# A mixture of experts run as 64 steps in one block, with the gate spread over the steps and the weight splits beside the layer norm

## What was changed

The loop over rounds is unrolled into one block of 64 steps, with no barrier between them; `up` of the first expert of a chunk waits for that chunk's `cur` to be split. The gate of rounds 1 to 3 is computed per half (8 tiles of tokens), its matmuls after step 2 or 10 of the 16 steps of the round before it, its VectorE part spread over four steps, and its Exp on ScalarE two steps later. The last quarter of the hidden tile's high part is made on ScalarE, not VectorE. GpSimd makes the splits of W1 and W2 during the layer norm; the split of `cur` goes chunk by chunk into the steps of round 0. The residual add and the store go chunk by chunk as the last round finishes them. Other edits of the diff only rename counters, give the gate's slices, or drop the unused argument that picked stages; they are left out.

```diff
-        loaded, first_high, w2_high_done = sems(nc, "moe_loaded", "moe_first_high", "moe_w2_high")
+        loaded, w1_split, w2_split = sems(nc, "moe_loaded", "moe_w1_high", "moe_w2_high")
...
-        layer_norm(nc, k, "ln4", k.x, cur, part(1, 4), part(1, 3))
+        def split_weights(pool):
+            pool.wait_ge(loaded, 16 * len(loads))
+            pool.tensor_copy(w1_high[:, :, :], w1[:, :, :]).then_inc(w1_split, 1)
+            pool.tensor_copy(select[:, :, :], select32[:, :, :])
+            pool.wait_ge(w1_split, 1)
+            low_part(pool, w1_low[:, :, :], w1[:, :, :], w1_high[:, :, :])
+            pool.tensor_copy(w2_high[:, :, :, :], w2[:, :, :, :]).then_inc(w2_split, 1)
+            pool.wait_ge(w2_split, 1)
+            low_part(pool, w2_low[:, :, :, :], w2[:, :, :, :], w2_high[:, :, :, :])
+        layer_norm(nc, k, "ln4", k.x, cur, part(1, 4), part(1, 3), aside=split_weights)
+        PER_ROUND = CHUNKS * EXPERTS
+        STEPS = ROUNDS * PER_ROUND
+        GATES = 2 * ROUNDS
+        HALF_TILES = TILES // 2
+        BY_DVE = FF_TILES - 1
+        (logits, logits_read, shifted, exped, chain, parts, turned, rows_done, spread, copied, up_done, gelu_done, down_done,
+         weighted, added, cur_high_done, cur_split, high_done, high_last, low_done, low_last, finished, stored) = sems(
+            nc, *(f"moe_{n}" for n in (
+                "logits", "logits_read", "shifted", "exp", "gate_chain", "parts", "weights_turned", "rows", "spread",
+                "spread_copied", "up", "gelu", "down", "weighted", "added", "cur_high", "cur_split", "hidden_high",
+                "hidden_high_last", "hidden_low", "hidden_low_last", "finished", "stored")))
+        def place(n):
+            return n // PER_ROUND, n // EXPERTS % CHUNKS, n % EXPERTS
+        def gate_after(n):
+            g = n // 8 + 1
+            return g if n % 8 == 2 and 2 <= g < GATES else None
...
+            @block.sync
+            def _(sp):
+                for c in range(CHUNKS):
+                    sp.wait_ge(finished, c + 1)
+                    sp.dma_start(store[:, cols[c]], k.x[:, cols[c]]).then_inc(stored, 16)
+                sp.wait_ge(stored, 16 * CHUNKS)
...
         with nc.Block() as block:
-            @block.vector
-            def _(dve):
-                high_part(dve, cur_high[:, :], cur[:, :]).then_inc(first_high, 1)
-                dve.wait_ge(loaded, 16 * len(loads))
-                high_part(dve, w1_high[:, :, :], w1[:, :, :]).then_inc(first_high, 1)
-                dve.wait_ge(first_high, 2)
-                low_part(dve, cur_low[:, :], cur[:, :], cur_high[:, :])
-                low_part(dve, w1_low[:, :, :], w1[:, :, :], w1_high[:, :, :])
-            @block.gpsimd
-            def _(pool):
-                pool.wait_ge(loaded, 16 * len(loads))
-                pool.tensor_copy(select[:, :, :], select32[:, :, :])
-                pool.wait_ge(w2_high_done, 1)
-                pool.tensor_tensor(w2_low[:, :, :, :], w2[:, :, :, :], w2_high[:, :, :, :].bitcast(F32), ALU.subtract)
-            @block.scalar
-            def _(act):
-                act.wait_ge(loaded, 16 * len(loads))
-                act.activation(w2_high[:, :, :, :], w2[:, :, :, :], ACT.Copy).then_inc(w2_high_done, 1)
...
-        with (nc.Fori(0, ROUNDS) as r,
...
-                    c, e = n // EXPERTS, n % EXPERTS
+                    r, c, e = place(n)
+                    if e == 0:
+                        pe.wait_ge(cur_split, CHUNKS * r + c + 1)
...
+                def gate_logits(g, turns):
+                    r, half = g // 2, g % 2
+                    if r:
+                        pe.wait_ge(added, PER_ROUND * (r - 1) + 8 * (half + 1))
+                        pe.wait_ge(logits_read, g - 1)
+                        pe.wait_ge(rows_done, turns)
+                    for t in range(HALF_TILES * half, HALF_TILES * (half + 1)):
+                        last = pe.matmul(k.psum[:, 6, t * EXPERTS:(t + 1) * EXPERTS], cur[:, t * P:(t + 1) * P],
+                                         wg[:, r, :], start=True, stop=True)
+                    last.then_inc(logits, 1)
+                def turn_weights(q):
+                    pe.wait_ge(parts, W_PARTS * max(q // 2, 1))
+                    pe.wait_ge(logits_read, max(q // 2, 1))
...
                 up(0)
-                pe.wait_ge(gate_w, 2)
-                for t in range(TILES):
-                    last = pe.matmul(k.psum[:, 6, t * EXPERTS:(t + 1) * EXPERTS], cur[:, t * P:(t + 1) * P],
-                                     wg_r[:, :], start=True, stop=True)
-                last.then_inc(logits, 1)
-                for n in range(NSTEP):
-                    if n != 1 and n + 1 < NSTEP:
+                gate_logits(0, 0)
+                gate_logits(1, 0)
+                for n in range(STEPS):
...
+                    g = gate_after(n)
+                    if g:
+                        gate_logits(g, n // EXPERTS + 2)
...
+                def gate_exp(tiles, count):
+                    act.wait_ge(shifted, count)
+                    act.activation(ex[:, tiles, :], ex[:, tiles, :], ACT.Exp).then_inc(exped, 1)
+                for n in range(STEPS):
...
+                    if n >= 2:
+                        act.wait_ge(down_done, n - 1)
+                    act.wait_ge(gelu_done, FF_TILES * (n + 1))
+                    act.activation(hidden_high[:, n % 2, BY_DVE, :], hidden[:, n % 2, BY_DVE, :], ACT.Copy)\
+                       .then_inc(high_last, 1)
                     if n == 0:
-                        act.wait_ge(shifted, 1)
-                        act.activation(ex[:, :, :], ex[:, :, :], ACT.Exp).then_inc(exped, 1)
+                        gate_exp(slice(0, TILES), 1)
...
+                    g = gate_after(n - 2)
+                    if g:
+                        gate_exp(slice(HALF_TILES * (g % 2), HALF_TILES * (g % 2 + 1)), g)
...
-                pool.tensor_copy(wg_r[:, :], wg[:, r, :]).then_inc(gate_w, 1)
-                pool.tensor_copy(bg_r[:, :], bg[:, r, :]).then_inc(gate_w, 1)
...
-                        pool.wait_ge(high_done, FF_TILES * (n + 1))
+                for n in range(STEPS + 1):
+                    if n < STEPS:
+                        f = BY_DVE
+                        pool.wait_ge(high_last, n + 1)
...
-                    for f in range(FF_TILES):
+                    for f in range(BY_DVE):
                         dve.wait_ge(gelu_done, FF_TILES * i + f + 1)
                         high_part(dve, hidden_high[:, i % 2, f, :], hidden[:, i % 2, f, :]).then_inc(high_done, 1)
                         if f:
                             lower(i, f - 1)
+                    lower(i, BY_DVE - 1)
...
+                def split_cur(q, done):
+                    c = q % CHUNKS
+                    if done:
+                        dve.wait_ge(added, done)
...
+                def finish(c):
+                    dve.wait_ge(added, STEPS - PER_ROUND + EXPERTS * (c + 1))
+                    dve.scalar_tensor_tensor(k.x[:, cols[c]], cur[:, cols[c]], part(1, 5)(c * CHUNK // SEQ),
+                                             k.x[:, cols[c]], ALU.mult, ALU.add).then_inc(finished, 1)
...
+                def shift_logits(r, tiles, groups):
+                    n = tiles.stop - tiles.start
+                    dve.wait_ge(logits, groups)
+                    bias = bg[:, r, :].unsqueeze(1).broadcast_to([P, n, EXPERTS])
+                    at = slice(tiles.start * EXPERTS, tiles.stop * EXPERTS)
+                    dve.tensor_tensor(logit[:, tiles, :], k.psum[:, 6, at].rearrange("p (t e) -> p t e", e=EXPERTS),
+                                      bias, ALU.add).then_inc(logits_read, 1)
+                    dve.wait_ge(logits_read, max(groups - 1, 1))
...
+                split_cur(0, 0)
+                split_hidden(0)
+                everything = slice(0, TILES)
+                shift_logits(0, everything, 2)
+                for d in range(1, EXPERTS):
+                    rank_logits(everything, d)
+                keep_two(everything)
+                normalise(everything, 1)
+                split_parts(everything, 1)
+                for i in range(STEPS):
+                    if i + 1 < STEPS:
                         split_hidden(i + 1)
+                    g = gate_after(i - 3)
+                    if g:
+                        dve.wait_ge(turned, 2 * g - 2)
+                        split_parts(tiles_of(g), g)
                     weigh(i)
+                    if i + 1 < CHUNKS:
+                        split_cur(i + 1, 0)
                     if i % EXPERTS == 2 and i > EXPERTS:
-                        split_cur(i // EXPERTS - 1)
-                split_cur(CHUNKS - 1)
-        with nc.Block() as block:
-            @block.vector
-            def _(dve):
-                for c in range(CHUNKS):
-                    dve.scalar_tensor_tensor(k.x[:, cols[c]], cur[:, cols[c]], part(1, 5)(c * CHUNK // SEQ),
```

(123 more changed lines are left out.)

58 lines of the change are left out of this document (11 added, 47 removed).

## The computation

```python
# B, S, H, F, E, R, TOPK = 4, 256, 128, 512, 4, 4, 2 in the reference; 2048 tokens in all
cur = layer_norm(x) * (1 + scale) + shift
for r in range(R):                                   # four rounds, one after the other
    logits = cur @ Wg[r] + bg[r]
    vals, idx = jax.lax.top_k(logits, TOPK)
    w = jax.nn.softmax(vals, axis=-1)
    cw = jnp.sum(jax.nn.one_hot(idx, E) * w[..., None], axis=1)
    hmid = jax.nn.gelu(jnp.einsum('nh,ehf->enf', cur, W1) + b1[:, None, :])
    y = jnp.einsum('enf,efh->enh', hmid, W2) + b2[:, None, :]
    cur = cur + jnp.einsum('ne,enh->nh', cw, y)
x = x + gate * cur                                   # and x is the output
```

## Where the time went without the edit

| what | value |
|---|---|
| median of 3 runs | 1954.28 us (1953.3 to 1956.46) |
| the profiled execution | 1954.34 us, span 1952.6 us |
| PE, DVE, ACT, POOL busy over the span | 82%, 72%, 58%, 31% |
| stage D: first DMA issue at, end of span | 1482.1 us, 1952.6 us |
| stage D: layer norm ends, splits begin | 1501.8 us, 1502.1 us |
| window 1560 to 1580 us | PE 20.00 us busy, DVE 18.11, ACT 10.04, POOL 9.98; granted clock 1.00 |
| window 1631 to 1636 us | PE 5.00 us busy; granted clock 0.50 |
| window 1944.86 to 1952.6 us | DVE 2.74 us busy, then the store of x, issued at 1948.33 us |
| DMA after the loads of stage D are issued | busy until about 1490 us |

### Profiler output for the unedited kernel

One profiled execution on the slowest core, in us unless ns is written; L12 is line 12 of the kernel. 1 busy time (PEld: TensorE's weight loads), 2 busy tenths in 40 slices (PEclk: granted clock), 3 DMA queues, 4 the chain that ended last, 5 costly groups with the idle time before them and its releaser, 6 DMA issues. The chain is left out here.

```text
span 1952.6 us, 29634 instructions
## 1 busy us (share of the span) xinstructions
PE 1605.0 (82%) x11120; PEld 874.2 (45%) x11120; DVE 1407.1 (72%) x2091; ACT 1129.6 (58%) x2178; POOL 604.3 (31%) x494
## 2 busy tenths in 40 slices
PE   6279999997578885888771999999965998989997
PEld 4012222223356653566540233333324776767775
DVE  3499999992766456664443999999925787869787
ACT  3228888885466733667341477777742554545454
POOL 2550000001566424564002122222211353535354
PEclk8659999998699986899885799999987898989899
DMA  2410001001011100111004001110011000000000
GB/s 69 145 34 18 18 18 28 7 1 47 28 23 29 26 19 23 29 29 26 1 5 163 17 18 21 24 36 5 4 28 49 1 1 0 0 0 0 0 0 21
DMA packets 56776, 49.14 MB, mean 25 GB/s; under 512 B 37800, under 2 KB 41256, under 8 KB 56016
## 3 DMA queue, kind: packets, MB, share of 16 engines
q1 hardware_dynamic: 56016, 45.29, 8.8%
q10 hardware_dynamic: 576, 2.16, 0.3%
q0 software_dynamic: 64, 0.07, 0.0%
HBM read 24.34 MB, written 14.68 MB: 20 GB/s over the span
## 5 line engine op out<-in xcount | busy, mean ns | idle before, releaser
L811 ACT ACTIVATE att_probs<-psum 128x512 f32<-128x512 f32 x1024 | 535.2, 602 | 214.4 <-PE psum L739 213.7
L822 DVE TENSOR_REDUCE att_neg_max<-psum 128x1 f32<-128x1024 f32 x512 | 600.8, 1219 | 77.2 <-PE psum L710 71.4
L710 PE MATMUL psum<-att_k_op,att_q_op 48*128 48x512 bf16 x1024 | 350.9, 409 | 89.2 <-PEq L370 67.7
L739 PE MATMUL psum<-att_q_op,att_k_op 50*128 50x512 bf16 x1024 | 314.0, 387 | 19.2 <-ACT att_probs L811 19.0
L1831 ACT ACTIVATE moe_hidden<-psum,moe_b 128x512 f32<-128x512 f32 x256 | 168.9, 690 | 136.6 <-PE psum L76 116.1
L757 PE MATMUL psum<-att_probs,att_v 128*32 128x512 f32 (+2 forms) x1664 | 203.1, 558 | 2.9 <-ACT att_sums L803 2.8
L739 PEld LDWEIGHTS psum<-att_q_op,att_k_op 50*128 50x128 bf16 x1024 | 78.2, 94 | 250.8 <-ACT att_probs L811 187.6
L64 DVE CAST moe_hidden_high<-moe_hidden 128x512 fp32r<-128x512 f32 x256 | 149.0, 599 | 41.7 <-ACT moe_hidden L1831 41.7
L1860 POOL TENSOR_TENSOR moe_hidden_low<-moe_hidden,moe_hidden_high 128x512 fp32r<-128x512 f32 x64 | 107.0, 1672 | 203.3 <-DVE moe_hidden_high L64 203.3
L710 PEld LDWEIGHTS psum<-att_k_op,att_q_op 48*128 48x128 bf16 x1024 | 72.6, 95 | 213.7 <-DVE att_neg_max L822 120.7
L898 POOL TENSOR_TENSOR att_diag<-att_probs,att_triangle 128x512 f32<-128x512 f32 x64 | 81.4, 1272 | 269.0 <-PE psum L760 176.7
(11 more groups left out here) (235 smaller groups left out, 2857.7 us busy)
## 6 DMA issues: line engine op xcount, KB each, us to landing
wl_v_shift<-wl_v SPq DMA_DIRECT2D x62, 128.0 KB, 2.3
att_q_op<-qk_parts SPq DMA_DIRECT2D x32, 192.0 KB, 3.2
att_k_op<-qk_parts SPq DMA_DIRECT2D x32, 192.0 KB, 4.2
qk_parts<-rot_hi SPq DMA_DIRECT2D x12, 256.0 KB
qk_parts<-plain_hi SPq DMA_DIRECT2D x12, 256.0 KB
qk_parts<-rot_mid SPq DMA_DIRECT2D x8, 256.0 KB
qk_parts<-plain_mid SPq DMA_DIRECT2D x8, 256.0 KB
moe_w<-in_moe_w SPq DMA_DIRECT2D x2, 1024.0 KB, 6.2
```

Source lines behind the costliest of these rows:

```text
L710: mm = pe.matmul(buf[:, half * CHUNK:(half + 1) * CHUNK], q_op[it % RING][at_rows(p, MAX_ROW), j, t * P:(t + 1) * P], k_op[it % RING][at_r ...
L739: pe.matmul(st_bank[e % 3], k_op[it % RING][at_rows(p, MAX_ROW + 2), j, t * P:(t + 1) * P], q_op[it % RING][at_rows(p, MAX_ROW + 2), j, ha ...
L811: act.activation(probs[:, g % PB, h, :], st_bank[e % 3], ACT.Exp, scale=scale).then_inc(exp_done, 1)
L822: dve.tensor_reduce(neg[:, t, p, j:j + 1], ring[e % 2], AX.X, ALU.max, negate=True).then_inc(ring_free, 1)
```

## Timing with the edit

The edit saved 1.6% of the run time.

| | kernel before | changed kernel |
|---|---|---|
| median | 1955.37 us (1953.3 to 1959.49, 4 runs) | 1924.16 us (1922.23 to 1925.69, 4 runs) |
| ratio | | 0.9837, 95% interval 0.9818 to 0.9857 |
| span of the profiled execution | 1952.6 us | 1923.0 us |

What follows compares the result with a forecast made beforehand. The prediction took TensorE to bound the kernel inside a round, with losses at the round boundaries. Its terms, 26 + 5 + 4 - 1 = 34 us gained, gave 1920 us, between 1908 and 1935.

Steps and rivals of the forecast that it cites:

- what TensorE loses at the three round boundaries: Between rounds: 4.65 us idle plus 5.8 us lost at each boundary, 10.4 us each, 31 us in all.
- what is given back among the steps: Six gate halves on TensorE: lower clock after some weak matmuls, small stalls behind ScalarE's two table loads, together 5 us.
- the 63 steps from first to last weighed sum, net: Middle of the stage: 31 us regained at the boundaries, 5 us given back, 26 us left.
- the entry into the stage: GpSimd makes the splits beside the layer norm from about 1490; first matmul near 1509, 5 us earlier.
- the end of the stage: Add and store follow chunk by chunk; most of 2.74 us of adds and part of the store go, 4 us.
- splitting cur by chunks in the first round: First round: splitting the chunks of cur there costs 1 us.
- The 5.8: Round start to first weighed sum: 21.5 us pass, for four halves (11.6) and the gate (4.1); 5.8 us lost.
- The prediction's way to slower: VectorE cannot hold the gate's operations; six halves each starve TensorE ten us, 60 us, about 1980 us; slower: chance 0.04.
- some 16 us for its splits: Stage entry: GpSimd makes the weight splits from about 1490 on, in some 16 us by its own rows.
- The slower layer norm that the prediction feared: Stage entry: GpSimd's splits slow VectorE's layer norm beside them; no separate size given, within the 5 us entry gain.

## Afterwards

### Why the total was right and some of its terms were not

The forecast was 1920 us, between 1908 and 1935; the changed kernel took 1924.16 us against 1955.37 us before, a ratio of 0.9837 (0.9818 to 0.9857). The direction and the total held. Inside the sum the middle of the stage gained 10 us less than forecast, and the entry, the end and the first round together 6.3 us more, so that the total came out nearer than its terms, in part by luck. In us gained:

| term of the forecast | forecast | measured |
|---|---|---|
| what TensorE loses at the three round boundaries | 31 | 33.6 |
| what is given back among the steps | -5 | -17.4 |
| the 63 steps from first to last weighed sum, net | 26 | 16.2 |
| the entry into the stage | 5 | 7.9 |
| the end of the stage | 4 | 6.1 |
| splitting cur by chunks in the first round | -1 | 0.4 |
| sum | 34 | 30.5 |

The first two measured values are differences from the kernel in which GpSimd's low part was left out, the only one in which TensorE lost nothing among the steps. Windows over the 63 steps of five kernels show it. The second number of a row is what TensorE was busy, the third from the end its granted clock. In this order: before; changed; with the rounds drained again; with the last cast back on VectorE; with GpSimd's low part left out.

```profile
1535.52:1940.55 405.03, 387.05 (x1707) 304.94 (x1707) 332.13 (x605) 214.91 (x338) 188.24 (x131) 0.96 0.00 0
1528.14:1917.01 388.87, 375.94 (x1677) 296.24 (x1707) 382.14 (x625) 256.92 (x406) 195.84 (x125) 0.99 0.01 2
1533.34:1936.97 403.63, 384.29 (x1677) 301.25 (x1707) 378.87 (x624) 256.41 (x406) 193.99 (x125) 0.97 0.01 2
1527.53:1905.69 378.16, 371.92 (x1677) 294.30 (x1707) 369.31 (x687) 218.12 (x344) 192.40 (x125) 1.00 0.01 3
1524.11:1895.58 371.47, 371.43 (x1677) 294.41 (x1707) 308.48 (x625) 255.92 (x406) 86.62 (x63) 1.00 0.01 3
```

In the last one TensorE does all its work, the gates among it, without idle time and at full clock, in 371.5 us. The kernel before is 33.6 us above that, 18.0 of them idle, and the changed kernel 17.4 us, 12.9 of them idle. What the kernel before lost, it lost at the boundaries: within its first round TensorE was busy for 81.57 of 81.61 us, at full clock.

**The main cause of the gain: TensorE no longer stops between rounds.** Before, each of the three boundaries had TensorE idle for 4.6 us and then at its lower clock, 1.2 GHz. In the changed kernel the 63 steps between the first and the last weighed sum take 388.9 us where they took 405.0. With only the drained boundaries put back, and all else of the change kept, they took 403.6 us and the kernel 1940.49 us. So the drain by itself is worth 14.8 us, nearly all of the 16.2 us that the steps gained. Everything else that was done to the steps (the hardware loop and its clearing of semaphores gone, the gate taken from the start of a round and spread, a cast moved to ScalarE) came to 1.4 us net. This is not because it did little: about 19 us gained and 17 us lost stand in it. The other gains of the stage are 7.9 us at its entry and 6.1 us at its end.

**The boundary was priced about right, for more than the drain.** The prediction took 10.4 us for each, 31 in all: 4.65 us of idle time, and 5.8 us lost in the filling of the pipeline, gate and slow clock together. The 33.6 us above are 11.2 for each. (The 5.8 is a little mixed: it takes the 21.5 us from the first round and the gate's 4.11 us from the second; in the first the gate's matmuls took 4.85.) The drain put back alone cost 4.9 us: 2.8 to 3.0 us of idle time, and then 8 to 13 matmuls at 0.43 us each instead of 0.23, up to 2.6 us more. The rest belongs to the restart of the hardware loop, to the gate at the start of a round and to the slow clock behind it; no run puts one of these back by itself.

**What was given back was priced too low, and put down to the wrong thing.** The prediction allowed 5 us for the lower clock behind the gate's weak matmuls and for ScalarE's table loads. This step failed. Behind the first half of a later gate the clock stayed at full speed, 2.4 GHz; the windows of the changed kernel, over the gate's matmuls and over the 5.4 us behind them, have 1.00 as the granted clock, and so have windows over the other five halves:

```profile
1584.70:1586.60 1.90, 1.90 (x18) 1.86 (x17) 1.90 (x3) 0.00 (x0) 0.55 (x1) 1.00 0.03 9
1586.60:1592.00 5.40, 5.40 (x23) 4.27 (x25) 5.23 (x15) 4.38 (x7) 2.44 (x2) 1.00 0.00 0
```

What was lost is TensorE's waiting for the parts of the gate's weights, 12.1 us in six waits, and 4.5 us more that its matmuls took. With the ranking left out, and the gate's matmuls and table loads kept, the waits were 3.2 us and the kernel took 1913.5 us. The clock did fall, behind two of the six waits, of 2.27 and 2.29 us; behind the longest, 2.58 us, it stayed at 1.00. After the one of 2.27 us the next matmuls ran at 1.2 GHz:

```profile
1710.81 0.59 PE L1795 MATMUL psum<-ident_bf,moe_weight_parts 128*12 128x128 bf16 x4 [2.27 <-DVE moe_weight_parts L1975]
...
1712.17 0.63 PE L75 MATMUL psum<-moe_hidden_low,moe_w_high 128*128 128x512 f32 x1
1712.60 0.63 PE L76 MATMUL psum<-moe_hidden_high,moe_w_low 128*128 128x512 f32 x1
```

**The prediction's way to slower was real, in small.** It named VectorE, too full to hold the gate's small operations, and priced it at 60 us as an unlikely case. It was there for 12.1 us of waits and the slower matmuls. What the prediction did not see is why VectorE was full: it stands still while GpSimd runs an operation that reads two tensors. A cast of 0.42 us took 1.51, a low part of 0.68 took 1.78, and a gate operation of 0.18 took 1.30, each of them begun just after a GpSimd operation and ended 0.04 to 0.6 us after it. The Trainium skill says the same in "SBUF — State Buffer", section "Who interferes with whom": VectorE operations with two inputs in SBUF, or copies and casts in a two-port mode, and GpSimd exclude each other, and the second to issue blocks until the first is through. The trace agrees: the weighed sum, with one of its large inputs in PSUM, took 0.73 to 0.75 us in all kernels, beside GpSimd or not.

**Part of the change worked against it, and the prediction had no term for it.** The cast of the last quarter was moved from VectorE to ScalarE. VectorE had 64 casts fewer, yet its casts and low parts together took 299 us instead of 279. While VectorE made that cast, it was also what GpSimd waited for, and so GpSimd's operation fell behind VectorE's last low part and beside the weighed sum, which it does not disturb. Released by ScalarE, it fell into VectorE's splits. With the cast back on VectorE the kernel took 1912.59 us, 11.6 us less than the changed kernel, and the steps 378.2 us. That is 26.8 us less than before, where the forecast had 26: without this move the middle of the stage comes out as forecast (33.6 less 6.7 us given back, where 31 less 5 was forecast). With GpSimd's low part left out instead, the low parts of VectorE took 0.68 us again, TensorE did not wait for the weight parts at all, and the kernel took 1906.79 us. There ScalarE still made the cast, so it is not ScalarE's added work that costs.

**The entry was priced too low.** The prediction had 5 us; the stretch from the stage's first load to its first expert matmul fell from 31.95 to 24.10 us, 7.9 us. With the weight splits put back behind the layer norm it was 29.9 us. So 5.8 us are the splits beside the norm, and the remaining 2.1 us are the splitting of cur by chunks: the first matmul waits for one chunk (0.43 and 0.69 us), where it had waited for a low part of all of cur that took 6.47 us beside GpSimd. Before, the end of the splits was at 1513.6 us, where the last of them ended:

```profile
1511.33 2.28 DVE L69 TENSOR_TENSOR moe_w_low<-moe_w,moe_w_high 128x2048 fp32r<-128x2048 f32 x1
```

The prediction gave GpSimd some 16 us for its splits; they took 13.3, from 1492.16 to 1505.50 us. The slower layer norm that the prediction feared was 1.3 us (from first load to its last operation 21.0 us, 19.7 before).

**The end too.** 4 us were forecast, the tail fell from 12.05 to 5.99 us. With adds and store put back into blocks of their own it was 10.3 us, and the kernel took 1930.13 us. The other 1.8 us are in the time from the last weighed sum to the first add, 4.3 us before and 2.4 in that run: the kernel before split the last chunk of cur once more there, from 1942.68 to 1943.83 us, though no round followed, and closed its loop.

What stays open: with the cast back on VectorE, 6.2 us of waits for the weight parts are left, and how they divide between VectorE's full steps and the order in which it makes the gate (it makes the weight parts behind the split of the next hidden tile) no run shows.

### What to carry to other kernels

A drained boundary costs what TensorE then idles and what it does at the lower clock after that, here 4.9 us each; with a loop restart and a serial stage at the start of each round it was 11.2. What such a boundary gives back can be lost again on the engine that must now hold the spread work, so count what that engine will hold. When work moves from VectorE to ScalarE, look at who waits for the moved operation: if it is GpSimd, its operation moves too, and may land beside VectorE operations that it stops. An engine whose operations have grown in duration with the same shapes is being stopped by another; its busy time is no measure of its work.

### What the runs showed of the hardware

VectorE operations of 128x8 to 128x24 elements, 0.16 to 0.21 us alone, take up to 1.31 us while GpSimd adds or subtracts 128x512 elements, so a chain of small operations is as exposed as a long one, which was not expected. GpSimd loses as well, as far as its rough spans show: its additions took 1.35 us in the mean before and 1.69 in the changed kernel, where the longest spans 4.54 us. Of the clock, it was not expected that 1.85 us of gate matmuls with 4 columns, among full ones, left it at 1.00; in the kernel before, 4.11 us of them at the start of a round were followed by matmuls at the lower clock.
